# A mixture-of-experts kernel on one core: the last block's digits finished on VectorE and sent from SBUF to SBUF

**Profile.** How to read it: one execution, slowest core, us unless ns; L and a number is a source line. 1 busy time by engine, 2 the same in 40 slices (tenths; PEclk the granted TensorE clock), 3 DMA queues, 4 the chain that set the end, 5 groups by cost and what they waited for, 6 DMA issues and landing times.

```text
span 2655.9 us, 48030 instructions
## 1 busy us (share of the span) xinstructions
PE 2278.8 (86%) x11466; PEld 1235.3 (47%) x11466; DVE 2513.5 (95%) x13427; ACT 1690.0 (64%) x3970; POOL 1747.4 (66%) x2109
## 2 busy tenths in 40 slices
PE   4478999989999889898999989898989888888878
PEld 3245545445454444454544545444445444443344
DVE  3699599999999999999999999999999999999993
ACT  2243677767677676676685766767766766666663
POOL 1133868667677677685785877767767677676673
PEclk9576999989898989898898999898989998989798
DMA  2202122222222221222221312122222122221211
GB/s 61 58 18 48 49 55 49 55 50 53 45 56 56 49 54 50 50 53 45 56 56 43 69 42 62 45 53 50 62 44 57 45 53 47 51 53 44 52 46 29
DMA packets 124846, 133.67 MB, mean 50 GB/s; under 512 B 39931, under 2 KB 112710, under 8 KB 124558
## 3 DMA queue, kind: packets, MB, share of 16 engines
q1 hardware_dynamic: 123140, 127.91, 20.7%
q0 software_dynamic: 880, 1.62, 0.2%
q10 hardware_dynamic: 546, 1.06, 0.1%
HBM read 102.77 MB, written 27.87 MB: 49 GB/s over the span
## 4 chain that ended last, share of the span: by engine, by line
DVE 85%; PE 7%; DMA 3%; issue 2%; ACT 1%; SPq 1%; POOL 1%; ACTq 0%; POOLq 0%
DVE idx L630 30%; DVE keys L632 29%; DVE vals L626 24%; PE ps L1232 1%; DMA rows<-digit_d 1%; DMA digit_d<-dcode 1%; DMA looked_s<-in_mask_in 1%; PE ps L1313 1%; DVE nmax L586 1%; PE ps L1286 1%; SPq L468 1%; DVE ntop L602 1%; PE ps L1220 1%; PE ps L1289 0%; DVE digits L607 0%
## 5 line engine op out<-in xcount | busy, mean ns | idle before, releaser
L1068 POOL TENSOR_TENSOR picked<-looked_s,code 128x384 f32<-128x384 f32 (+1 forms) x896 | 880.8, 991 | 498.9 <-ACT looked_s L815 497.2
L630 DVE FIND_INDEX8 idx<-vals,keys 128x8 uint16<-128x192 f32 x2712 | 940.1, 347 | 0.0
L626 DVE MAX8 vals<-keys 128x8 f32<-128x192 f32 x2712 | 820.6, 342 | 41.8 <-ACT keys L769 41.8
L815 ACT ACTIVATE looked_s<-ps 128x384 f32<-128x384 f32 (+1 forms) x896 | 440.0, 491 | 648.9 <-PE ps L1232 647.1
L632 DVE MATCH_REPLACE8 keys<-vals,keys 128x192 f32<-128x192 f32 x2486 | 840.3, 338 | 0.0
L1232 PE MATMUL ps<-code,table 128*128 128x384 f32 (+1 forms) x1824 | 839.8, 544 | 0.0
L805 ACT ACTIVATE code<-ps 128x768 f32<-128x768 f32 (+1 forms) x896 | 725.1, 809 | 57.5 <-PE ps L1220 53.5
L1220 PE MATMUL ps<-rows,codew 17*128 17x384 bf16 (+1 forms) x1824 | 320.3, 348 | 213.1 <-ACT code L805 146.3
L1220 PEld LDWEIGHTS ps<-rows,codew 17*128 17x128 bf16 x1824 | 86.8, 92 | 769.1 <-ACT code L805 400.8
L1232 PEld LDWEIGHTS ps<-code,table 128*128 128x128 f32 x1824 | 311.9, 203 | 203.9 <-issue 161.3
L1289 PE MATMUL ps<-xwt,wexp 96*96 96x128 f32 x1792 | 265.0, 294 | 35.9 <-ACT xwt L776 33.6
(11 more groups left out here) (161 smaller groups left out, 2250.7 us busy)
## 6 DMA issues: line engine op xcount, KB each, us to landing
wexp<-in_w_exp SPq DMA_DIRECT2D x58, 576.0 KB, 4.4
wdown<-in_w_down SPq DMA_DIRECT2D x58, 576.0 KB, 4.5
digit_d<-dcode SPq DMA_DIRECT2D x56, 384.0 KB, 2.6
rows<-digit_d SPq DMA_DIRECT2D x224, 96.0 KB
table<-norm_d SPq DMA_DIRECT2D x448, 3.0 KB
patch<-in_patches SPq DMA_DIRECT2D x16, 108.0 KB, 4.9
tok_d<-h SPq DMA_DIRECT2D x16, 84.8 KB
norm_d<-hs SPq DMA_DIRECT2D x16, 84.8 KB
```

The lines of the kernel that those rows point to most:

```text
L626: nc.vector.max(vals[:, par, e, at], from_keys[:, e, :]).then_inc(chain, 1)
L630: found = nc.vector.max_index(idx[:, par, e, at], vals[:, par, e, at], from_keys[:, e, :])
L815: nc.scalar.activation(looked_s[:, o % 4, 0:w], ps[:, LOOK_B[o % 2], 0:w], ACT.Copy).then_inc(looked_out, 1)
L1068: nc.gpsimd.tensor_tensor(picked[:, o % PICKS, w], looked_s[:, o % 4, w], code[:, o % 4, 1, w], ALU.mult).then_inc(picked_ready, 1)
```

**Old kernel.**

| | before |
|---|---|
| median of 3 runs | 2657.36 us (2656.84 to 2658.69) |
| the profiled execution, its own time | 2657.78 us |
| the profiled execution, its span | 2655.9 us |
| busy: TensorE, VectorE, ScalarE, GpSimd | 86%, 95%, 64%, 66% |
| share of the chain of waits on VectorE | 85% |
| TensorE busy from 2578 to 2587 us | 1.09 of 9.00 us |
| TensorE busy from 2587 to 2597 us, granted clock | 9.34 of 10.00 us, 0.72 |
| TensorE busy from 2597 to 2624 us, granted clock | 25.76 of 27.00 us, 1.00 |

**Reference program.**

```python
pe = softmax(posembed @ pos_w + pos_b)
y = _moe_mlp(hidden_states, sg_w, su_w, sd_w)
for i in range(16):
    gate_feature = hidden_states * pe[i] @ gate_w + gate_b
    gate_weight, gate_idx = jax.lax.top_k(gate_feature, 96)       # 96 of 192 per token and expert
    gate_weight = softmax(gate_weight)
    gathered = jnp.take_along_axis(hidden_states, gate_idx, axis=-1)
    y = y + _moe_mlp(gathered * gate_weight, eg_w[i], eu_w[i], ed_w[i])
...                                                               # layer norm, silu MLP, residual
```

**Modification.** For block 56 alone, VectorE itself writes the digits in bf16 and their squares behind the splitting of the indices. SyncE then sends them from SBUF to SBUF, with four small transfers for each octet, 64 in all (8 partitions of 768 bytes each), and each octet has a semaphore of its own that `make_code` waits on; the store to DRAM and the four loads of this block are gone. For the blocks 49 to 55 ScalarE's copy (with GpSimd's square) stands at step 11 of the block before and no longer at step 8, and for block 56 ScalarE waits for the sorted block at step 12. The exponentials follow in the four steps behind it. For the first 48 blocks nothing changes.

```diff
@@ -147,10 +147,17 @@
 REST_GATES = {3: (2, 0), 7: (2, 1)}
 TURN = 3
 DOWN_LAG = 4
-PREPARE = 8
+PREPARE, PREPARE_LATE = 8, 11
 FINAL_PE = {9: 0, 11: 1, 15: 2}
 FINAL_ACT = {3: "y", 4: "square", 6: "norm", 10: "zt", 12: "st1", 16: "out"}
 FINAL_POOL = {3: 0, 4: 1, 12: 2, 17: 3}
+
+
+def prepare_steps():
+
+    at = {OCT * (n - 1) + (PREPARE_LATE if n > LAST - 8 else PREPARE): n for n in range(1, LAST)}
+    at[OCT * (LAST - 1) + PREPARE_LATE + 1] = LAST
+    return at
 
 
 def block_no(t, g):
@@ -187,6 +194,8 @@
 
 
 UNIT_AT = unit_steps()
+PREPARE_AT = prepare_steps()
+EXP_AT = {step + 1 + e: (n, e) for step, n in PREPARE_AT.items() for e in range(GRP)}
 GATE_AT = gate_steps()
 TURN_AT = {OCT * (n + 1) + TURN: n for n in range(LAST + 1)}
 LAST_UNITS = [UNIT_AT[AFTER + spot] for spot in TAIL_SPOTS]
@@ -371,6 +380,7 @@
         packed, gated = sem("packed"), sem("gated")
         chains = sem("chain_first"), sem("chain_second")
         plain, ranked, coded, digits_out, rows_in = sem("plain"), sem("ranked"), sem("coded"), sem("digits_out"), sem("rows_in")
+        rows_last = [sem(f"rows_last_{o}") for o in range(OCT)]
         inverted, weights_ready = sem("inverted"), sem("weights_ready")
         code_done, code_ready = sem("code_done"), sem("code_ready")
         table_in = sem("table_first_in"), sem("table_second_in")
@@ -472,20 +482,30 @@
                     n = block_no(t, g)
                     w = experts_of(n) * TOP
                     sp.wait_ge(coded, n + 1)
-                    sp.dma_start(digit_d[n % 2].rearrange("a k p c -> p (a k) c")[:, :, 0:w],
-                                 dcode[:].rearrange("p a k c -> p (a k) c")[:, :, 0:w]).then_inc(digits_out, 16)
-                    sp.wait_ge(digits_out, 16 * n + 16)
-                    if n >= 2:
-                        sp.wait_ge(code_done, OCT * n - OCT)
-                    for a in range(2):
-                        for k in range(2):
-                            at = code_base(n, a) + PER * k
-                            sp.dma_start(rows[at:at + PER, :, 0:w],
-                                         digit_d[n % 2, a, k].rearrange("(o t) c -> t o c", o=OCT)[:, :, 0:w]).then_inc(rows_in, 16)
-                    if t == 0:
-                        build_table(1, 0)
-                    elif g == 0:
-                        build_table(t, 1)
+                    if n < LAST:
+                        sp.dma_start(digit_d[n % 2].rearrange("a k p c -> p (a k) c")[:, :, 0:w],
+                                     dcode[:].rearrange("p a k c -> p (a k) c")[:, :, 0:w]).then_inc(digits_out, 16)
+                        sp.wait_ge(digits_out, 16 * n + 16)
+                        if n >= 2:
+                            sp.wait_ge(code_done, OCT * n - OCT)
+                        for a in range(2):
+                            for k in range(2):
+                                at = code_base(n, a) + PER * k
+                                sp.dma_start(rows[at:at + PER, :, 0:w],
+                                             digit_d[n % 2, a, k].rearrange("(o t) c -> t o c", o=OCT)[:, :, 0:w]).then_inc(rows_in, 16)
+                        if t == 0:
+                            build_table(1, 0)
+                        elif g == 0:
+                            build_table(t, 1)
+                    else:
+                        for o in range(OCT):
+                            if o == 0:
+                                sp.wait_ge(code_done, OCT * n - OCT)
+                            own = slice(PER * octet(o), PER * octet(o) + PER)
+                            for a in range(2):
+                                for k in range(2):
+                                    at = code_base(n, a) + PER * k
+                                    sp.dma_start(rows[at:at + PER, octet(o), :], dcode[own, a, k, :]).then_inc(rows_last[o], 16)
                     for i in stored_before(n):
                         store_image(i)
                         if i + 2 < IMAGES:
@@ -605,6 +625,11 @@
                     src = idx[:, par, 0:many].rearrange("p e r -> p (e r)")
                     nc.vector.tensor_scalar(digits[:, 0, 0:many * TOP], src, 4, None, ALU.logical_shift_right)
                     nc.vector.tensor_scalar(digits[:, 1, 0:many * TOP], src, LO - 1, None, ALU.bitwise_and).then_inc(ranked, 1)
+                    if n == LAST:
+                        dve.wait_ge(ranked, n + 1)
+                        dve.wait_ge(digits_out, 16 * n)
+                        nc.vector.tensor_tensor(dcode[:, :, 0, :], digits[:], digits[:], ALU.mult)
+                        nc.vector.tensor_scalar(dcode[:, :, 1, :], digits[:], 1.0, None, ALU.mult).then_inc(coded, 1)
                     dve.sem_clear(chains[last])
 
                 def slot(t, g):
@@ -828,10 +853,12 @@
                         attend_out(*OUT_STAGE[step])
                     for pair in MORE_STAGE.get(step, ()):
                         attend_more(*pair)
-                    if o == PREPARE and n < LAST:
-                        prepare(n + 1)
-                    if o > PREPARE and o - PREPARE <= experts_of(n + 1) and n < LAST:
-                        exponentials(n + 1, o - PREPARE - 1)
+                    if step in PREPARE_AT and PREPARE_AT[step] < LAST:
+                        prepare(PREPARE_AT[step])
+                    if step in PREPARE_AT and PREPARE_AT[step] == LAST:
+                        act.wait_ge(ranked, LAST + 1)
+                    if step in EXP_AT:
+                        exponentials(*EXP_AT[step])
                     if step in FINAL_ACT_AT:
                         final(*FINAL_ACT_AT[step])
 
@@ -1044,8 +1071,8 @@
                         weigh(n - 1)
                     if o == 2 and n <= LAST:
                         invert(n)
-                    if o == PREPARE and n < LAST:
-                        square(n + 1)
+                    if step in PREPARE_AT and PREPARE_AT[step] < LAST:
+                        square(PREPARE_AT[step])
                     if step - 1 in UNIT_AT:
                         hide(*UNIT_AT[step - 1][0:3])
                     if step in OUT_STAGE:
@@ -1208,7 +1235,9 @@
                     ins.then_inc(gated, 1)
 
                 def make_code(n, o):
-                    if o == 0:
+                    if n == LAST:
+                        pe.wait_ge(rows_last[o], 64)
+                    elif o == 0:
                         pe.wait_ge(rows_in, 64 * n + 64)
                     if n or o:
                         pe.wait_ge(code_ready, OCT * n + o)
```

**Outcome.** The kernel now needs 0.71% more time.

| | before | after |
|---|---|---|
| median | 2657.1 us (4 runs) | 2674.8 us (4 runs, 2673.0 to 2677.64) |
| after / before | | 1.0071, 95% interval 1.0054 to 1.0089 |
| the profiled execution, its own time | 2657.78 us | 2677.64 us |
| the profiled execution, its span | 2655.9 us | 2675.5 us |

What follows compares the result with a forecast made beforehand. VectorE bounds the kernel until the last sort, then a serial 11.9 us tail: 2585.1 + 1.3 + 1.4 + 2.6 = 2590.4 for the first rows, gaining 6.6 us. Forecast 2651 us, range 2647 to 2656.

Steps and rivals of the forecast that it cites:

- This term of the sum: SyncE's issuing for block 56: four issues per octet, 1.38 us for the first, 1.4 up to 1.74 us for later ones.
- a supply that keeps up: Block 56's later octets: four issues take 1.4 to 1.74 us, about what TensorE takes for a step.
- a tail that moves forward: From block 56's first code to the span's end, 58.9 us with TensorE almost always busy at first, simply moves forward.
- a price of 0.7 us: Strongest way to slower, block 56: 0.7 us per small transfer, last octet at 2634, about 2668 us; slower had chance 0.12.
- the change would not touch VectorE's work up to the end of the last sort: Up to the end of the last sort VectorE sets the pace, and its work there stays unchanged.
- the later copies would meet slack and not hold it: Blocks 49 to 55: later copies meet slack like ScalarE's 8.80 us idle at step 8 and should not hold VectorE.
- VectorE finishes the digits quickly: Block 56's copy and square, 2.4 us before, take an estimated 1.3 us on VectorE.
- the other engines use the wait there for four more steps: ScalarE's 8.80 us idle at step 8 gets used for four steps, leaving little but step 13 when digits come.
- forecast as 6.6: Block 56's first rows stand at 2590.4 us instead of the first code at 2597.02, gaining 6.6 us.
- the four issues: Block 56's first octet: four issues take 1.38 us, then a landing estimated at 2.6 us.

**Why the prediction was wrong.**

Forecast were 2651 us, a gain of 6.6; measured were 2674.8 against 2657.1, a loss of about 18. Two causes were shown, and each was measured by itself. In the profiled executions the change cost 12.8 us in the tail (from the end of the last sort to the end of the span), most of it by the 64 small transfers, and 6.7 us in the sort (VectorE's last twelve blocks ahead of the tail), by GpSimd's work beside it.

The main cause in the tail is SyncE's time to issue the 64 transfers. The prediction took 0.345 us for one, from the loads that read DRAM, up to 0.44 from other loads out of DRAM, and concluded that the supply would keep up with TensorE's steps. With SBUF as the source one took 0.68 us (43.28 us for 64), so an octet of four needed 2.7 us, where TensorE had used one in (2623.25 - 2597.02) / 15 = 1.75. This term of the sum was mis-sized by a factor of two. With the transfers alone, and the copies back at step 8, the kernel took 2665.73 us (1.0039 of the time before), and its tail 81.8 us in place of 71.3. With 64 transfers of the same size and number out of DRAM they took 22.67 us in all, TensorE's matmuls waited for rows only ahead of the first octet, and the tail was 66.6 us in the one execution. So the rest of the step, a supply that keeps up and a tail that moves forward, holds at the price of DRAM as the source. The prediction had named a price of 0.7 us, with the last octet at 2634 and a time of 2668, as the strongest way to a slower kernel, and given a slower kernel a chance of only 0.12. With the transfers alone the last octet came at 2632.89. The Trainium skill (DMA: Bandwidth & Descriptors, Issuing engines are not separate DMA queues) calls the time to initiate a DMA "usually small relative to the DMA itself". Here it was not small: issuing took 0.62 us of the 1.74 from the start of the last issue to the landing, and the issues ahead of it took over 42 us.

The main cause ahead of the tail is GpSimd, which keeps VectorE from its short passes. The prediction said that the change would not touch VectorE's work up to the end of the last sort, and that the later copies would meet slack and not hold it. That step failed. With the copies at step 8 the other engines stand still when a sort ends, GpSimd with them; with the copies at step 11 they have fallen behind VectorE and are still at work at that time. The three short passes behind each sort, over the largest keys and the digits, can then last until GpSimd's products end: one took 2.71 us in place of 0.15 and ended within 0.05 us of them. Over thirteen blocks the passes took 21.0 us in place of 11.0; the last of them, 3.3 us longer, falls into the tail. With the late copies alone, and everything of block 56 through DRAM, the kernel took 2670.14 us (1.0045); in its profiled execution the tail was as before (70.5 us), the sort 12.4 us longer, and the passes 12.9. With needless products given to GpSimd in the kernel before, copies untouched, the passes grew from 11.0 to 16.3 us and the sort by 4.6. The Trainium skill (SBUF — State Buffer, Who interferes with whom) states it so: VectorE in its two-port modes, which scalar passes from SBUF to SBUF can enter, and GpSimd exclude each other for a whole instruction, and "the other **fully blocks**". The trace agrees, with the 2.71 us pass, which sat out three products of GpSimd and not only one. Which mode the passes ran in, no run here shows, and taking VectorE off that port was not tried.

The slack did not suffice for the other engines either. TensorE's waits for rows rose from 4.1 to 52.8 us with the late copies, since only three steps are left to cover the way through DRAM. In the changed kernel TensorE came to the first code of block 56 at 2608.54 us, 17.2 us behind the last pass over the largest keys (12.4 before), and found its rows there. With the late copies alone it came free for this code 536.7 us behind the same pass twelve blocks earlier; with the transfers alone it did so at 519.2, and in the kernel before it used the first rows at 530.5. This lateness set the end in neither profiled execution, since something later hid it: the last of the 64 transfers in the one, the longer sort, behind which TensorE still waited 5.96 us, in the other. By these numbers it would cost some 6 us (536.7 - 530.5, an estimate) if the sort ended in time; no run shows this.

What held: VectorE finishes the digits quickly (0.56 and 0.35 us where GpSimd left it alone, 1.3 us forecast for both), and with the copies at step 8 the other engines use the wait there for four more steps. With the transfers alone the first code then came 5.7 us behind the last pass over the largest keys in place of 12.4. These 6.7 us, forecast as 6.6, are in part luck: the four issues took 2.8 us and not 1.4, and the rows stood about 1.2 us behind the last of them and not 2.6. The gain was there for the first octet and gone by the last, 7.7 us late. With both parts undone, and only VectorE's finishing and ScalarE's wait at step 12 kept, the time was that of before, 2655.33 against 2655.07 us (ratio 0.9987 to 1.0026).

Whether the two causes simply add up is not settled: 10.5 us more tail with the transfers alone and 12.4 us more sort with the late copies alone stand against 12.8 and 6.7 together. The ratios 1.0039 and 1.0045 against 1.0071 would allow it within their intervals. Why the late copies cost the sort 12.4 us in one execution and 6.7 in the other is open, and each is one execution; the passes are longer where they happen to fall into GpSimd's work.

**What to carry to other kernels.**

A chain of many small transfers is priced by the issue of one, taken from a row with the same source and destination memory; a row with another source can have another price, and here it was off by a factor of two. An engine's idle time is not free for work before it is clear what other engine runs undisturbed because of it: look at the short passes of the bounding engine in the stretches where the idle one happens to be at work. And a wait that grows from 4 to 53 us does not show by itself what set the end: here a longer sort or the transfers came later still and hid it, and where both are mended it may be next.

**What was not expected of the hardware.**

SyncE took 0.62 us (median) to issue a transfer of 8 partitions x 768 bytes from SBUF to SBUF, and 0.295 us for the same out of DRAM. Why is open. A pass of VectorE over 128 x 4 elements, 0.15 us alone, took up to 2.94 us beside GpSimd's products (with the late copies alone; three products of 2.90 us in all began at the same time). And a wait in the tail cost TensorE its clock for a while: with the transfers alone the granted clock was 1.00 (2.4 GHz) from 2578 to 2588 us, 0.50 (1.2 GHz) from 2592.2 to 2597, behind a wait of 4.40, and 1.00 again from 2602 to 2610. A pair of code matmuls took 0.50 us behind that wait and 0.34 ahead of it.
